# Transposes of 64 tokens in two row groups, in the two middle phases of a cross-attention stack

### What is the reference?

```python
def _L0_xattn_ref(x, cond, wq, wk, wv, wo, norm_w):      # and L2
    xn = rmsnorm(x, norm_w)
    q = (xn @ wq).reshape(B, T, N_HEADS, HEAD_DIM)
    k = (cond @ wk).reshape(B, S, N_KV_HEADS, HEAD_DIM)
    v = (cond @ wv).reshape(B, S, N_KV_HEADS, HEAD_DIM)
    qg = q.reshape(B, T, N_KV_HEADS, n_rep, HEAD_DIM)
    scores = jnp.einsum('btgrd,bsgd->bgrts', qg, k) * scale
    attn = jax.nn.softmax(scores.astype(jnp.float32), axis=-1).astype(q.dtype)
    out = jnp.einsum('bgrts,bsgd->btgrd', attn, v).reshape(B, T, N_HEADS * HEAD_DIM)
    return residual + out @ wo

def _L1_xattn_ref(hidden_states, encoder_hidden_states, ...):   # and L3
    ...
    logits = jnp.einsum('bhqd,bhkd->bhqk', q, k) * scale
    ...
    logits = logits + col_bias[None, None, :, :]
    probs = jax.nn.softmax(logits, axis=-1)
    out = jnp.einsum('bhqk,bhkd->bhqd', probs, v)
    ...
    out = out @ Wo + bo
    out = out + residual
    return out
```

### What was edited?

In phases 1 and 2 of each iteration, `half_transposes` takes the place of two calls of `transposes`. It issues sixteen transposes of 64 tokens by 128 keys; tokens 0 to 63 of a tile lie in the upper row group and go to TB, tokens 64 to 127 in the lower and go to MX. Both blocks of the pair are signalled by increments on the last transpose of each row group, and its waits cover both banks. ScalarE's copies read 2 x 4 x 64 columns of a bank, for two key blocks, and write them to their places in `pF`. On TensorE, the opening pair of the third phase (phase 2) stands behind one output product and the last scores where it stood behind the scores alone, and its second pair one product later too. Phases 0 and 3 keep their transposes.

```diff
--- before.py
+++ after.py
@@ -191,6 +191,14 @@
 
             src = sKG[it // BATCH].rearrange("(j d) s b k -> b d s j k", d=HD_G)[it % BATCH]
             return kG4[32 * r:32 * r + 32, :, :, KEYS * r:KEYS * (r + 1)].bitcast(F32), src
+
+        def halves(ap):
+
+            return ap.rearrange("p c (tt r n) -> p r c tt n", r=2, n=P // 2)
+
+        def t_out(t):
+
+            return t_bank(1, t)[:, :].rearrange("p (c tt n) -> p c tt n", c=2, n=P // 2)
 
         def fold_part(i, part):
 
@@ -448,8 +456,7 @@
                 a = 2 * it + ph
                 for c in range(DC):
                     if ph == 1 and c in (1, 2):
-                        transposes(it, 1, 2 * c - 2, first)
-                        transposes(it, 1, 2 * c - 1, first)
+                        half_transposes(it, 1, c - 1, first)
                     elif ph == 1 and c == DC - 1:
                         mixing(it, 1, 0)
                     elif c == DC - 1 and not first:
@@ -488,24 +495,42 @@
                 k = 4 * it + ph
                 pr = prob[(ph - 1) % 2]
                 pe.wait_ge(S["normed"], 8 * (k - 1) + 4 * (t // 4) + 4)
-                if first and ph == 1 and t < 2:
-                    pe.wait_ge(S["ev_d" if t else "ev_a"], 2 * MASKED)
-                elif ph == 0:
+                if ph == 0:
                     pe.wait_ge(S["pt_lo"], 16 * it - 8 + max(t - 1, 0))
-                elif ph == 3 and t > 1:
+                elif t > 1:
                     pe.wait_ge(S["pt_lo"], 16 * it + t - 1)
-                elif ph == 1 and t < 2:
-                    pe.wait_ge(S["pt_lo"], 16 * it)
-                elif t < 2:
-                    pe.wait_ge(S["ot_lo"], 4 * (2 * it + ph - 2) + 3 + t)
-                elif t in (4, 5):
-                    pe.wait_ge(S["ot_lo"], 4 * (2 * it + ph - 1) + t - 3)
-                else:
-                    pe.wait_ge(S["pt_hi"], 8 * (k - 1) + t - 1)
+                else:
+                    pe.wait_ge(S["ot_lo"], 8 * it + 7 + t)
                 out = t_bank(ph, t)
                 for tt in range(TT):
                     last = pe.transpose(out[:, tt * P:(tt + 1) * P], pr[:, tt, t * P:(t + 1) * P], ident[:, :])
                 last.then_inc(S["trans"], 1)
+
+            def half_transposes(it, ph, p, first):
+
+                k = 4 * it + ph
+                pr = prob[(ph - 1) % 2]
+                pe.wait_ge(S["normed"], 8 * (k - 1) + 4 * (p // 2) + 4)
+                if first and ph == 1 and p == 0:
+                    pe.wait_ge(S["ev_a"], 2 * MASKED)
+                    pe.wait_ge(S["ev_d"], 2 * MASKED)
+                elif ph == 1 and p == 0:
+                    pe.wait_ge(S["pt_lo"], 16 * it)
+                elif p == 0:
+                    pe.wait_ge(S["ot_lo"], 4 * (2 * it + ph - 1))
+                elif p == 2:
+                    pe.wait_ge(S["ot_lo"], 4 * (2 * it + ph - 1) + 2)
+                else:
+                    pe.wait_ge(S["pt_hi"], 8 * (k - 1) + 2 * p)
+                for c in range(2):
+                    for tt in range(TT):
+                        for r in range(2):
+                            rows = slice(64 * r, 64 * r + 64)
+                            keys = slice((2 * p + c) * P, (2 * p + c + 1) * P)
+                            cut = slice(c * 256 + tt * 64, c * 256 + tt * 64 + 64)
+                            last = pe.transpose(t_bank(ph, r)[:, cut], pr[rows, tt, keys], ident[rows, rows])
+                            if c == 1 and tt == TT - 1:
+                                last.then_inc(S["trans"], 1)
 
             def open_out(it, ph, c, tail=False):
 
@@ -625,27 +650,24 @@
             def grouped_grouped(it, first):
 
                 scores(it, 1, 0, first)
-                transposes(it, 1, 4, first)
-                transposes(it, 1, 5, first)
+                half_transposes(it, 1, 2, first)
                 scores(it, 1, 1, first)
                 out_part(it, 1, 0, 0)
                 scores(it, 1, 2, first)
-                transposes(it, 1, 6, first)
-                transposes(it, 1, 7, first)
+                half_transposes(it, 1, 3, first)
                 out_part(it, 1, 0, 1)
                 scores(it, 1, 3, first)
                 out_part(it, 1, 1, 0)
                 scores(it, 1, 4, first)
                 out_part(it, 1, 1, 1)
                 mixing(it, 1, 1)
-                for u in range(5, STEPS):
-                    scores(it, 1, u, first)
-                transposes(it, 2, 0, first)
-                transposes(it, 2, 1, first)
+                scores(it, 1, 5, first)
+                scores(it, 1, 6, first)
                 out_part(it, 1, 2, 0)
+                scores(it, 1, 7, first)
+                half_transposes(it, 2, 0, first)
                 out_part(it, 1, 3, 0)
-                transposes(it, 2, 2, first)
-                transposes(it, 2, 3, first)
+                half_transposes(it, 2, 1, first)
                 out_part(it, 1, 2, 1)
                 out_part(it, 1, 3, 1)
                 mixing(it, 2, 0)
@@ -655,12 +677,10 @@
                 scores(it, 2, 0, first)
                 out_part(it, 2, 0, 0)
                 scores(it, 2, 1, first)
-                transposes(it, 2, 4, first)
-                transposes(it, 2, 5, first)
+                half_transposes(it, 2, 2, first)
                 out_part(it, 2, 0, 1)
                 scores(it, 2, 2, first)
-                transposes(it, 2, 6, first)
-                transposes(it, 2, 7, first)
+                half_transposes(it, 2, 3, first)
                 out_part(it, 2, 1, 0)
                 scores(it, 2, 3, first)
                 out_part(it, 2, 1, 1)
@@ -830,8 +850,12 @@
                 act.wait_ge(S["trans"], 8 * (4 * it + ph - 1) + t + 1)
                 if ph in (0, 3) and t in (3, 5, 7):
                     act.wait_ge(S["prodd"], 3 * (2 * it - (ph == 0)) + t // 2)
-                to = pT[:, t % 2, 0, :] if ph in (0, 3) else pF[:, t % 4, :]
-                act.activation(to, t_bank(ph, t)[:, :], ACT.Copy).then_inc(S["pt_hi"], 1)
+                if ph in (0, 3):
+                    to, out = pT[:, t % 2, 0, :], t_bank(ph, t)[:, :]
+                else:
+                    at = t // 2 * 2 % 4
+                    to, out = halves(pF[:, at:at + 2, :])[:, t % 2], t_out(t)
+                act.activation(to, out, ACT.Copy).then_inc(S["pt_hi"], 1)
 
             def ot_hi(a, j):
                 act.wait_ge(S["mixed"], 2 * a + j // 2 + 1)
```

### What does the profiler show before the change?

The page is one execution under the profiler, slowest core; times in us unless marked ns, Lnnn a source line. Parts: engine busy times, 40 slices in busy tenths (PEclk is TensorE's granted clock), DMA queues, the critical chain, the costliest instruction groups (busy, mean ns, idle before and its releaser), DMA issues.

```text
span 1508.2 us, 23315 instructions
## 1 busy us (share of the span) xinstructions
PE 1487.8 (99%) x8480; PEld 1232.5 (82%) x8480; DVE 989.6 (66%) x1644; ACT 744.5 (49%) x1317; POOL 912.7 (61%) x825
## 2 busy tenths in 40 slices
PE   7998999999999999999999999999999999999998
PEld 7987887888778887888788877888788877887787
DVE  5676757765776657665776667565766577666764
ACT  4566576335733564346633573346533663357321
POOL 0074467557765587567756686468756775568541
PEclk9999999999999999999999999999999999999999
DMA  9999562122312231132212232143113231222101
GB/s 323 327 405 409 199 232 91 42 79 84 126 52 69 98 119 50 44 126 83 79 46 76 92 112 64 34 136 119 43 43 103 81 101 53 65 99 91 57 1 56
DMA packets 101649, 170.12 MB, mean 113 GB/s; under 512 B 17056, under 2 KB 51360, under 8 KB 95520
## 3 DMA queue, kind: packets, MB, share of 16 engines
q1 hardware_dynamic: 97552, 151.06, 30.3%
q10 hardware_dynamic: 3824, 17.04, 2.8%
q0 software_dynamic: 160, 0.53, 0.1%
HBM read 116.95 MB, written 51.65 MB: 112 GB/s over the span
## 4 chain that ended last, share of the span: by engine, by line
PE 87%; POOL 4%; DVE 3%; ACT 2%; SPq 1%; DMA 1%; issue 1%; ACTq 0%; DVEq 0%
PE OB L375 16%; PE OB L376 15%; PE OB L377 15%; PE SB L375 10%; PE SB L377 9%; PE SB L376 9%; POOL xhl L1344 4%; PE TB L507 3%; PE MX L507 3%; PE TB L543 1%; PE SB L484 1%; DMA s_fm<-prob 1%; PE OB L430 1%; PE OB L427 1%; ACT xhl L851 1%
## 5 line engine op out<-in xcount | busy, mean ns | idle before, releaser
L1315 POOL TENSOR_TENSOR prob<-prob,small 128x512 f32<-128x512 f32 x256 | 278.7, 1091 | 255.3 <-DVE small L1115 255.0
L816 ACT ACTIVATE prob<-prob 128x512 f32<-128x512 f32 x128 | 80.8, 632 | 274.2 <-DVE prob L1102 271.6
L1093 DVE SCALAR_TENSOR_TENSOR prob<-SB,aux 128x512 f32<-128x512 f32 x128 | 88.0, 688 | 182.4 <-PE SB L377 181.8
L1309 POOL TENSOR_TENSOR prob<-prob,small 128x512 f32<-128x512 f32 x128 | 136.2, 1064 | 117.3 <-DVE small L1087 117.0
L375 PE MATMUL SB<-foldM,xhl 128*128 128x512 f32 x512 | 203.9, 398 | 1.6 <-issue 0.3
L375 PE MATMUL OB<-pT,foldN 128*128 128x512 f32 x512 | 205.0, 400 | 0.0
L376 PE MATMUL OB<-pT,foldN 128*128 128x512 f32 x512 | 199.8, 390 | 0.0
L377 PE MATMUL SB<-foldM,xhl 128*128 128x512 f32 x512 | 199.7, 390 | 0.0
L377 PE MATMUL OB<-pT,foldN 128*128 128x512 f32 x512 | 199.7, 390 | 0.0
L376 PE MATMUL SB<-foldM,xhl 128*128 128x512 f32 x512 | 199.4, 389 | 0.0
L1087 DVE TENSOR_REDUCE small<-prob 128x8 f32<-128x512 f32 x128 | 87.1, 680 | 93.0 <-ACT prob L826 91.6
(11 more groups left out here) (140 smaller groups left out, 3851.4 us busy)
## 6 DMA issues: line engine op xcount, KB each, us to landing
prob<-in_wkvM_dram SPq DMA_DIRECT2D x32, 512.0 KB, 8.4
ring<-s_fm SPq DMA_DIRECT2D x64, 256.0 KB, 5.5
ring<-s_fn SPq DMA_DIRECT2D x128, 128.0 KB, 2.6
out_dram<-x ACTq DMA_DIRECT2D x15, 1024.0 KB, 3.9
s_fm<-prob SPq DMA_DIRECT2D x16, 512.0 KB, 8.4
wraw<-in_wqG_dram SPq DMA_DIRECT2D x8, 1024.0 KB, 6.8
s_fn<-x SPq DMA_DIRECT2D x16, 512.0 KB, 5.8
ring<-in_xT_dram SPq DMA_DIRECT2D x32, 256.0 KB, 3.2
```

The lines of the kernel that those rows point to most:

```text
L816: act.activation(own, own, ACT.Exp).then_inc(S["exped"], 1)
L1093: dve.scalar_tensor_tensor(out=own, in0=bank, scalar=M_SCALE, in1=row, op0=ALU.mult, op1=ALU.add).then_inc(S["biased"], 1)
L1309: pool.tensor_tensor(own, own, hmax[u % 2].unsqueeze(2).broadcast_to([P, HH, KEYS]), ALU.subtract).then_inc(S["evac"], 1)
L1315: pool.tensor_tensor(own, own, rsum[u % 2].unsqueeze(2).broadcast_to([P, HH, KEYS]), ALU.mult).then_inc(S["normed"], 1)
```

### How fast was the old version?

| what | value |
|---|---|
| three runs | 1506.8, 1509.15, 1509.26 us; median 1509.15 |
| profiled execution | 1509.95 us, span 1508.2 us |
| granted TensorE clock | 0.998 of full speed |
| TensorE matmul (PE) | busy 1487.8 us, 99% of the span |
| TensorE weight loads (PEld) | busy 1232.5 us, 82% |
| VectorE, GpSimd, ScalarE | 66%, 61%, 49% |
| transposes | 1024 of 128x128, half into TB (272 ns mean), half into MX (273 ns) |
| chain that ended last | PE 87%, POOL 4%, DVE 3%, ACT 2% |

### What was expected?

TensorE, busy for 99% of the span, was taken to bound the kernel. 64 pairs saving 0.22 us each gave 14 us, less 1 us for new waits: from 1509.15 to 1496 us, range 1480 to 1522.

### What happened to the run time?

The kernel needs nearly the same time, 0.13% less.

The changed kernel takes 1505.74 us (median of 20 runs, 1503.94 to 1508.23), the kernel before, run beside it, 1507.7 us (median of 20). The ratio is 0.9987, with a 95% interval of 0.9981 to 0.9993: 2 us faster, where 13 us (1509.15 to 1496) were predicted.

What follows compares the result with a forecast made beforehand.

Steps and rivals of the forecast that it cites:

- The direction and the limit: Whole kernel: TensorE, busy for 99% of the span, bounds it; faster by over 0.2% was given a chance of 0.60.
- the price of a pair of half-size blocks: Two middle phases: eight couples at 0.08 us cost 0.64 us, where a pair of full transposes cost 0.87; saves 0.22.
- The split into load and streaming: A full transpose's 0.11 us: 128 columns stream in about 0.06 us, the other 0.05 should be an unhidden weight load.
- One alternative: Transposes of the middle phases: load alone sets the pace, some 0.01 us saved per couple, 5 us in all, 1504.
- All of them lie on the path: All 64 pairs (4 a phase, 2 phases, 8 iterations) were claimed to count towards the kernel's time.
- the forecast 14 us: Two middle phases: 64 pairs, each saving 0.22 us, make 14 us.
- all new waits: Waits from later bank releases and the new order of the third phase's opening pair: 1 us put on them.
- The slower case: Row groups' loads one after another, unhidden: couple 0.15, pair 1.2 us, total 1529; slower by over 0.2% had chance 0.25.

### Why was the prediction wrong?

- **The direction and the limit were right.** TensorE bounds the kernel, and 64 pairs of blocks got cheaper. It forecast 1496 us, 13 us less than the 1509.15 us known then; measured were 1505.74 against 1507.7 us, 2 us less.

- **The step that failed is the price of a pair of half-size blocks, 0.64 us.** It was built as eight couples of 0.08 us with nothing around them. Measured, the couples are cheaper than that, 0.061 us each: with every couple issued twice a pair took 1.335 us instead of 0.84. What was left out is a fixed cost of 0.35 us for going from matmuls over all 128 rows into row groups of 64 and back. This is the main cause of the measured outcome: 8 x 0.061 + 0.35 = 0.84 us, against 0.88 us for a pair of full transposes, so 0.04 us is saved where 0.22 was forecast, and 64 x 0.04 = 2.6 us where 14 was. It was shown in isolation: one half transpose put between the full blocks of the old kernel, 64 times in all, made it 18.5 us slower; each cost 0.35 us, of which about 0.06 are its own streaming and 0.29 the way in and out. The weight loads show what goes with it: in a stream a load starts while the matmul ahead of its own still streams, and at the change of shape it starts only with its own matmul. Why the engine doesn't load ahead there wasn't tried.

- **That cost could be read beforehand.** The old kernel goes in and out of row groups in its mixing. From the product at 871.75 us, done by 871.98, the first matmul of the mixing starts at 872.07, 0.09 late, and the product behind it, at 873.09, is followed by its next after 0.34 us instead of 0.23. The prediction took from the folding only how fast couples follow each other, not the time around them. The rows of the old kernel's timeline are these:

```profile
871.75 0.39 PE L377 MATMUL OB<-xqhl,wqo 128*128 128x512 f32 x1
872.07 0.61 PE L543 MATMUL TB<-pF,vG 64*32 64x512 f32 x1
...
873.09 0.50 PE L375 MATMUL OB<-xqhl,wqo 128*128 128x512 f32 x1
873.43 0.39 PE L376 MATMUL OB<-xqhl,wqo 128*128 128x512 f32 x1
```

- **The split into load and streaming was wrong, though harmless.** It added 0.05 us of load to 0.06 us of streaming for a full transpose. But in a run of transposes the next load starts while the one ahead streams, and a couple took 0.061 us, not the 0.05 + 0.03 of that sum. What sets the 0.11 us between full transposes isn't shown: the half transposes had half the columns to stream and half the rows to load, and float32 matmuls of a single column with full loads follow each other at 0.11 us too. Without the fixed cost a pair would have saved 0.88 - 0.49 = 0.39 us.

- **One alternative came close by luck.** Were the loads alone to set the pace, at 0.1 us each, the prediction had 5 us of gain and 1504 us, near the 1505.74 measured. The mechanism was not that one: a couple took 0.061 us, and the gain was lost around the group, not in it.

- **"All of them lie on the path" was wrong for a quarter of them.** With half of the transposes of these two phases left out, a pair was 0.44 us cheaper, but the kernel gained 21 us and not 28. Between the sixth scores of the second phase and the first scores of the third, a chain over ScalarE, VectorE and GpSimd (copy, maximum, subtraction, exponential, then the low parts of `xhl`) sets the pace, and the two pairs in that stretch give their savings back as waits. GpSimd starts on those low parts 10.27 us after the mixing ahead of the sixth scores, whether TensorE takes 11.02 us from there to its next mixing (before), 10.71 (after) or 10.39 (half of the transposes left out). Only with a slower opening pair did it start later (10.72 with the halves alone). By this even the forecast 14 us would have become some 10.

- **The new order is worth nothing by itself, and neither are the halves; only together do they gain.** The prediction put 1 us on all new waits. The order took away a wait of 0.18 us an iteration at the opening pair of the third phase (the first pair of transposes issued for it), and the first scores of that phase then waited 0.2 to 0.3 us longer for GpSimd, up to 2.4 us in eight iterations; with the order alone the kernel took 1508.29 us against 1508.88. With the halves alone it took 1508.91 us, and an iteration even grew from 164.87 to 165.13 us, because a pair that fills both banks at once waited 0.43 us for the second one. An iteration of the changed kernel gains 0.2 us (164.87 to 164.67 us), 8 x 0.2 = 1.6 us, next to the 2 us measured.

- **The slower case did not happen.** It had the loads of the two row groups go one after another, at 0.15 us a couple. The trace has a couple every 0.06 us, both halves starting within 0.01 us. The Trainium skill says the same in "TensorE: Matmul & The Clock Gate", Part 3, "Measured speedup vs the span model": matmuls in different row groups start about 4 ns apart, and a pack lasts as long as one matmul plus that for each further tile. The trace agrees on the starts; for the pack as a whole the measurement decides, and here the way in and out adds 0.35 us.

### What carries over to other kernels?

Price a packed group by the distance between the full-size instructions on both sides of it, not by the pace inside it: here a change to row groups and back cost 0.35 us, as much as six couples of 64 columns, so groups should be long, or lie next to others of the same shape (the latter wasn't tried). Here a couple took 0.061 us where a full transpose took 0.11, so it took seven couples to earn back the 0.35 us, and a group had eight. Before counting n copies of a saving, look for the stretch in which another engine's chain sets the pace; leaving out part of the work and timing the kernel gives the exchange rate directly (here 21 us for 28). An instruction group that takes two banks at once waits for the later one, so it has to be moved behind other work when it replaces one that took them in turn.

### What did the runs show of the hardware?

- A change from 128-row matmuls to 64-row ones and back costs TensorE 0.35 us, in parts of 0.09, 0.05, 0.10 and 0.10 us. The rows of the matmuls name no wait for it; those of the weight loads show a pause of 0.35 us (863.04, "issue") at the way in, where the first load isn't started ahead. TensorE counted as 99% busy throughout. The Trainium skill says in "Perfetto Trace Analysis", "Identifying the Most-Contended Engine", that the busy share of matmuls is a poor measure of how near TensorE is to its limit. This trace agrees: the share is 99% both before and after.
- Float32 transposes in a stream cost 0.11 us for 128 columns over 128 rows and 0.061 us for a couple of 64 columns in two row groups, though every one loads new weights.
- Float32 matmuls of a single column, each with a load of 128x128, start 0.11 us apart in a stream (eight took 0.95 us with the last one's end), as far apart as full transposes and further than couples of 64 columns. Why wasn't tried.
